# Attention scores in pairs of heads on two 64-row tiles, q and k in two fp32r parts

## What was changed

Scores are computed for two heads at a time, one in rows 0 to 63 and one in rows 64 to 127, into two neighbouring banks. q and k are kept in two fp32r parts (three products, 48 rows, and two rows for the maximum) in place of three bf16 parts (six products, 96 rows, and three rows). A quad has 6 units in place of 12, each over two banks, and M and S units share three pairs of banks. The mask is added by two half-height matmuls per head. Stack loads are 8 DMAs in place of 12, place_max is two in place of one, and their order on SyncE's queue is place_max of quad g, then the load of quad g+4 after the S units of quad g. The loops over batches are unrolled; x is loaded once; the bias of the output projection is added to it during projection.

```diff
-K_PARTS = (0, 0, 1, 1, 0, 2)
-Q_PARTS = (0, 1, 0, 1, 2, 0)
-NP_ = len(K_PARTS)
-SR = NP_ * DH
-SM = SR + 3
+NPART = 2
+SR = (NPART + 1) * DH
+HIGH_AT = (0, 1)
+SM = SR + NPART
+HALF = P // 2
+PAIRS = QH // 2
...
-        qk_parts = nc.dram_tensor("qk_parts", [2, 3, QUADS * QH * DH, S], BF16, kind="Internal").ap()
+        qk_parts = nc.dram_tensor("qk_parts", [2, B, H, DH, NPART, S], F32, kind="Internal").ap()
...
+        m_parts = sb("m_parts", [P, P], F32R)
+        m_rows = sb("m_rows", [NPART * QH * NT, P], F32R)
...
-        M_UNITS = [(i, h, n) for i in range(NT) for n in (2 if i < NT // 2 else 1,) for h in range(0, QH, n)]
-        S_UNITS = [(j, h, n) for j in range(NT) for n in (1 if j < NT // 2 else 2,) for h in range(0, QH, n)]
+        M_UNITS = ((3, 0, 1), (3, 1, 1), (2, 0, 1), (2, 1, 1), (1, 0, 2), (0, 0, 2))
+        S_UNITS = ((0, 0, 1), (0, 1, 1), (1, 0, 1), (1, 1, 1), (2, 0, 2), (3, 0, 2))
         U = len(M_UNITS)
-        SLOTS = 3
-        STEPS = NQ * U
-        assert STEPS % SLOTS == 0
-        S_LAST = {max(u for u in range(U) if S_UNITS[u][0] == j): j for j in range(NT)}
-        M_TURN, S_LAG, V_LAG = 17, 22, 16
-        PV_LAG, O_COPY, O_TURN = S_LAG + 4, S_LAG + 15, S_LAG + 17
-        def item(b, s, lag):
-            d, n = divmod(s - lag, STEPS)
-            if isinstance(b, int) and not 0 <= b + d < B:
-                return None
-            if lag == 0 and d < 0:
-                return None
-            return b + d, n
+        UNITS = U * QUADS
+        S_LAG, M_TURN, V_LAG = 2 * U, U + 2, 2 * U - 2
+        S_DONE = {1: 0, 3: 1, 4: 2, 5: 3}
+        PV_STEPS = {S_LAG + 4: 0, S_LAG + 6: 1, S_LAG + 7: 2, S_LAG + 8: 3}
+        O_COPY, O_TURN, O_KEEP = S_LAG + 9, S_LAG + 10, S_LAG + 11
+        STEPS = UNITS + O_KEEP - U + 1
+        def m_slot(s):
+            return 2 * (2 * s % 3)
+        def s_slot(s):
+            return 2 * ((2 * s + 1) % 3 if s < UNITS else 1 + s % 2)
+        def unit(s, lag=0):
+            return divmod(s - lag, U) if 0 <= s - lag < UNITS else None
+        def quad_at(s, lag):
+            return (s - lag) // U if (s - lag) % U == 0 and 0 <= s - lag < UNITS else None
...
+        def batches(turn, project):
+            turn(0)
+            turn(1)
+            for b in range(B):
+                project(b)
+                if b + 2 < B:
+                    turn(b + 2)
...
+            def load_x(b):
+                sp.dma_start(xb[:, b * NT:(b + 1) * NT], x[b * NT:(b + 1) * NT].rearrange("n p c -> p n c")
+                             ).then_inc(x_loaded[b], 16)
...
-            def load_stack(b, q):
-                wait(sp, scored, U * (NQ * b + q - NQ + 1))
-                for t in range(NP_):
-                    for side, st, which in ((0, q_st, Q_PARTS), (1, k_st, K_PARTS)):
-                        src = qk_parts[side, which[t], bass.ds((NQ * b + q) * qk_rows, qk_rows)]
-                        sp.dma_start(st[q][t * DH:(t + 1) * DH], src.rearrange("(h d) n -> d h n", h=QH)
+            for b in range(1, B):
+                load_x(b)
+            def store_batch(b):
+                for m in range(4):
+                    heads = slice(m % 2 * (H // 2), (m % 2 + 1) * (H // 2))
+                    sp.wait_ge(low_made, 4 * b + m + 1)
+                    sp.dma_start(qk_parts[m // 2, b, heads].rearrange("h d t n -> (h d) t n"), parts[m].bitcast(F32)
+                                 ).then_inc(parts_stored[m], 16)
+            def load_stack(g):
+                b, q = divmod(g, NQ)
+                wait(sp, scored, U * (g - NQ + 1))
+                for side, st in ((0, q_st[q]), (1, k_st[q])):
+                    for f in range(2):
+                        heads = slice(q * QH + f * PAIRS, q * QH + (f + 1) * PAIRS)
+                        both, to = qk_parts[side, b, heads], HALF * f
+                        sp.dma_start(st[to:to + NPART * DH].bitcast(F32), both.rearrange("h d t n -> (d t) h n")
                                      ).then_inc(stack_loaded[q], 16)
-            def place_max(b, q):
-                sp.wait_ge(m_copied, NQ * b + q + 1)
-                sp.dma_start(q_st[q][SR:SM].rearrange("p h n -> p (h n)"), m_rows[:]).then_inc(m_placed, 16)
-            for i in range(AR):
-                sp.wait_ge(parts_stored[i], 16 * (B - 3))
-            load_stack(0, 0)
-            store_batch(B - 2)
-            load_stack(0, 1)
+                        sp.dma_start(st[to + NPART * DH:to + SR].bitcast(F32),
+                                     both[:, :, HIGH_AT[side]].rearrange("h d n -> d h n")
+                                     ).then_inc(stack_loaded[q], 16)
+            def place_max(g):
+                sp.wait_ge(m_copied, g + 1)
+                for f in range(2):
+                    to, n = HALF * f + SR, NPART * PAIRS * NT
+                    sp.dma_start(q_st[g % NQ][to:to + NPART].rearrange("p r n -> p (r n)").bitcast(F32),
+                                 m_rows[n * f:n * (f + 1)].bitcast(F32)
+                                 ).then_inc(m_placed, 16)
...
+            for b in range(B - 1):
+                store_batch(b)
+            sp.wait_ge(ones_rows, NQ)
+            for m in range(4):
+                sp.wait_ge(parts_stored[m], 16)
+            load_stack(0)
+            load_stack(1)
             store_batch(B - 1)
-            for i in range(AR):
-                sp.wait_ge(parts_stored[i], 16 * B)
+            load_stack(2)
+            load_stack(3)
             sp.wait_ge(template_made, 2)
-            def fill(b):
-                n = -(-RT // B)
-                first = RT - n if isinstance(b, int) and b == B - 1 else b * n
-                assert (B - 1) * n <= RT
-                for dst, w in ((rows_in, D), (rows_rest, RW)):
-                    rows = dst[bass.ds(first * P, n * P)].rearrange("(t p) c -> p t c", p=P)
-                    sp.dma_start(rows, template[:, 0:w].unsqueeze(1).broadcast_to([P, n, w])).then_inc(zero_rows, 16)
-            def stacks(b):
-                for q in range(NQ):
-                    if q < 2:
-                        load_stack(b, q + 2)
-                    elif not (isinstance(b, int) and b == B - 1):
-                        load_stack(b + 1, q - 2)
-                    place_max(b, q)
-                fill(b)
-            stacks(0)
-            with sp.Fori(1, B - 1) as b:
-                stacks(b)
-            stacks(B - 1)
+            for g in range(QUADS):
+                if g % NQ == 0 and g:
+                    for m in range(4):
+                        sp.wait_ge(parts_stored[m], 16 * min(g // NQ + 2, B))
+                place_max(g)
+                if g + NQ < QUADS:
+                    load_stack(g + NQ)
+                if g % NQ == 2:
+                    fill(g // NQ)
...
-            def middle(b):
-                for m in range(4):
-                    pool.wait_ge(rest_made, 4 * b + m + 1)
-                    pool.tensor_tensor(parts[m][:, 1], rest[m], zeros[:, 0:1].broadcast_to([P, S]),
-                                       ALU.add).then_inc(mid_made, 1)
...
+                pool.wait_ge(x_turned, b + 1)
                 some = xb[:, b * NT:(b + 1) * NT]
                 pool.tensor_tensor(some, some, bo[:].unsqueeze(1).broadcast_to([P, NT, D]), ALU.add).then_inc(xb_made, 1)
...
-                    act.activation(qk32[m], ps[:, 2 + m], ACT.Identity, bias=bqk[:, m:m + 1]).then_inc(qk_read, 1)
+                    act.wait_ge(qk_projected, 4 * b + m + 1)
                     wait(act, parts_stored[m], 16 * b)
-                    act.activation(parts[m][:, 0], ps[:, 2 + m], ACT.Identity, bias=bqk[:, m:m + 1]).then_inc(qk_read, 1)
-            batches(act, high_parts, project)
+                    act.activation(parts[m][:, HIGH_AT[m // 2]], ps[:, 2 + m], ACT.Identity, bias=bqk[:, m:m + 1]).then_inc(high_made, 1)
...
+                    wait(act, pv_done, NT * (g - 1) + j + 1 if g else 0)
+                    dst = probs[j].rearrange("p (f r) n -> p f r n", f=2)[:, :, r:r + n].rearrange("p f r n -> p f (r n)")
+                    act.activation(dst, ps[:, s_slot(s):s_slot(s) + 2, 0:n * w], ACT.Exp, scale=SCALE).then_inc(exped, 1)
...
+                    v.scalar_tensor_tensor(parts[m][:, 1 - high], ps[:, 2 + m], bqk[:, m:m + 1], parts[m][:, high].bitcast(F32),
+                                           ALU.add, ALU.subtract).then_inc(low_made, 1)
...
+                    nm = negmax[g % 2][:].rearrange("p (f r t) -> p f r t", f=2, r=PAIRS)
+                    src = ps[:, m_slot(s):m_slot(s) + 2, 0:n * w]
+                    if n == 1:
+                        v.tensor_reduce(nm[:, :, r, i:i + 1], src, AX_X, ALU.max, negate=True).then_inc(max_found, 1)
...
+                        pe.wait_ge(stack_loaded[q], 16 * 8 * (g // NQ + 1))
+                    if unit(s - 2, S_LAG):
+                        pe.wait_ge(exped, s - 2 - S_LAG + 1)
+                    else:
+                        wait(pe, max_found, s - 2)
```

(184 more changed lines are left out.)

181 lines of the change are left out of this document (57 added, 124 removed).

## The program it belongs to

```python
q, k, v = (split_heads(x @ w + b) for w, b in ((w_q, b_q), (w_k, b_k), (w_v, b_v)))
scores = einsum('bhsd,bhtd->bhst', q, k) / 4          # causal: -inf above the diagonal
out = einsum('bhst,bhtd->bhsd', softmax(scores), v)
x = layernorm(x + merge_heads(out) @ w_o + b_o)
# a shared SwiGLU of width 704, and one of 7 experts chosen per token by a router
x = layernorm(x + 0.5 / total * shared(x) + p / total * expert[sel](x))
```

## Baseline

| | |
|---|---|
| Time, median of three | 957.87 us |
| Profiled execution | 954.57 us, span 952.8 us |
| Mean granted clock of TensorE | 0.979 of full speed |
| PE busy | 880.1 us, 92% |
| DVE busy | 613.2 us, 64% |
| ACT busy | 549.7 us, 58% |
| POOL busy | 473.3 us, 50% |
| From 30 to 95 us (projection) | PE busy 57.83 of 65 us, DMA share 0.77 |
| From 95 to 105 us (into attention) | PE busy 4.86 of 10 us |
| From 240 to 400 us (attention) | PE busy 153.99, DVE 122.35, ACT 107.78 of 160 us, DMA share 0.46 |

### Profiler output for the unedited kernel

How to read it: one execution, slowest core, us unless ns; L and a number is a source line. 1 busy time by engine, 2 the same in 40 slices (tenths; PEclk the granted TensorE clock), 3 DMA queues, 4 the chain that set the end, 5 groups by cost and what they waited for, 6 DMA issues and landing times.

```text
span 952.8 us, 21646 instructions
## 1 busy us (share of the span) xinstructions
PE 880.1 (92%) x6355; PEld 681.7 (72%) x6355; DVE 613.2 (64%) x1337; ACT 549.7 (58%) x1007; POOL 473.3 (50%) x723
## 2 busy tenths in 40 slices
PE   5988789999999999989897999999899999999993
PEld 5877344545544554459886888888799999999992
DVE  5888976877777877648745456444356656566552
ACT  4655166766766666778832333333267777777772
POOL 3445443444444544499005668311558178078751
PEclk9999899999999999999998999999999999999997
DMA  6778564535446256110001234101441432211420
GB/s 213 237 241 226 152 171 132 140 87 138 132 91 151 86 137 137 25 56 2 1 1 61 89 122 133 51 23 40 160 137 38 139 112 88 101 45 35 143 95 13
DMA packets 82158, 99.69 MB, mean 105 GB/s; under 512 B 12461, under 2 KB 77742, under 8 KB 81072
## 3 DMA queue, kind: packets, MB, share of 16 engines
q1 hardware_dynamic: 76048, 68.42, 26.4%
q0 software_dynamic: 6048, 30.45, 9.0%
HBM read 62.70 MB, written 36.51 MB: 104 GB/s over the span
## 4 chain that ended last, share of the span: by engine, by line
PE 73%; issue 8%; SPq 5%; DMA 5%; POOL 3%; DVE 3%; ACT 1%; POOLq 0%; DVEq 0%; ACTq 0%
PE ps L1341 15%; PE ps L1273 12%; PE ps L1211 7%; PE ps L1182 6%; PE ps L1197 6%; SPq L445 4%; DMA arena<-m_rows 3%; PE ps L1351 3%; PE ps L1352 3%; PE ps L1326 3%; POOL arena L551 3%; PE ps L1145 2%; PE ps L1354 2%; PE ps L1183 2%; PE ps L1297 2%
## 5 line engine op out<-in xcount | busy, mean ns | idle before, releaser
L913 DVE TENSOR_REDUCE negmax<-ps 128x1 f32<-128x384 f32 (+3 forms) x384 | 212.8, 598 | 66.8 <-PE ps L1183 66.1
L750 ACT ACTIVATE arena<-ps 128x512 f32<-128x512 f32 (+2 forms) x384 | 177.8, 530 | 71.8 <-PE ps L1197 70.1
L1182 PE MATMUL ps<-arena 96*128 96x384 bf16 (+3 forms) x512 | 142.8, 306 | 6.4 <-issue 5.1
L1197 PE MATMUL ps<-arena 99*128 99x256 bf16 (+3 forms) x512 | 132.2, 301 | 15.1 <-DMA arena<-m_rows 14.5
L1341 PE MATMUL ps<-w_split,xh 128*128 x456 | 125.6, 384 | 0.3 <-issue 0.3
L1273 PE MATMUL ps<-sx_hi,w_split 128*128 128x512 f32 x320 | 102.0, 401 | 9.3 <-DVE sx_lo L992 9.3
L1183 PE MATMUL ps<-mask_q,ident_bf 128*128 128x128 bf16 x512 | 104.3, 223 | 0.0
L1211 PE MATMUL ps<-arena 128*32 128x512 f32 (+3 forms) x1024 | 95.9, 446 | 1.3 <-POOL arena L608 1.3
L1341 PEld LDWEIGHTS ps<-w_split,xh 128*128 128x128 f32 x456 | 83.1, 190 | 13.1 <-issue 0.5
L1182 PEld LDWEIGHTS ps<-arena 96*128 96x128 bf16 x512 | 49.5, 98 | 50.1 <-DVE negmax L913 31.0
L606 POOL TENSOR_TENSOR idle<-zeros 128x1 f32<-128x1 f32 x128 | 24.7, 193 | 114.4 <-ACT arena L750 108.5
(11 more groups left out here) (183 smaller groups left out, 2163.1 us busy)
## 6 DMA issues: line engine op xcount, KB each, us to landing
arena<-qk_parts SPq DMA_DIRECT2D x384, 64.0 KB, 2.8
raw<-in_w_sets POOLq DMA_DIRECT2D x7, 2176.0 KB, 9.0
qk_parts<-arena SPq DMA_DIRECT2D x32, 384.0 KB, 2.6
arena<-in_x SPq DMA_DIRECT2D x16, 512.0 KB, 5.2
rows_rest<-template SPq DMA_DIRECT2D x8, 645.0 KB, 6.2
rows_in<-template SPq DMA_DIRECT2D x8, 640.0 KB, 3.4
arena<-rows_rest SPq DMA_DIRECT2D x38, 129.0 KB, 2.1
arena<-rows_in SPq DMA_DIRECT2D x38, 128.0 KB, 2.2
```

What stands on the lines that cost most here:

```text
L750: act.activation(probs[j][:, h:h + n], ps[:, 3 + t[1] % SLOTS, 0:n * w].rearrange("p (h n) -> p h n", h=n), ACT.Exp, scale=SCALE).then_inc ...
L913: v.tensor_reduce(nm[:, h:h + n, i:i + 1], ps[:, t[1] % SLOTS, 0:n * w].rearrange("p (h n) -> p h n", h=n), AX_X, ALU.max, negate=True).th ...
L1182: pe.matmul(dst, q_st[q][0:SR, h0 + a, i * P:w], k_st[q][0:SR, h0 + a, 0:w], start=True, stop=False)
L1197: mm = pe.matmul(ps[:, 3 + t[1] % SLOTS, a * w:(a + 1) * w], k_st[q][0:SM, h0 + a, j * P:(j + 1) * P], q_st[q][0:SM, h0 + a, j * P:S], sta ...
```

## Expected

Attention, TensorE-bound before at about 9.9 us a quad, would wait on SyncE's queue order: 28 x 14 + 30 = 422 us against 317, 105 more, less 15 for projection and some 5 for bias adds; predicted 1035 us, range 980 to 1080.

## On the chip

Run time went up by 33.8%.

The kernel after took 1280.33 us (median of four, 1279.45 to 1280.83) against 957.36 us: 1.3376 times the time before, 95% interval 1.3341 to 1.3412. The forecast had the sign and the place, but not the size: 1035 us, at most 1080. Some executions of a kernel are slower, at a lower granted clock; comparisons go by the others, and where a profile caught a slow one (968.41 us, the kernel with the load behind the next place_max) its rows are read only for the order of the queue and for stretches at the full clock.

A forecast was written before the change was run, and what follows sets the result against it.

The forecast's parts named there:

- the sign and the place: Whole kernel: slower, chance 0.87 (faster 0.10, within 0.5% 0.03), decided in attention by the order on SyncE's queue.
- the queue: Attention, SyncE's queue: place_max stands behind the load of quad g+4, so about 7.8 us a quad nearly nothing else runs.
- the clock: TensorE in attention: its clock may fall in the gaps, which adds a little; no number given.
- a quad's work: Attention after the wait: five steps priced by VectorE and ScalarE, 5.5 to 7 us; M and S units cost TensorE half.
- the five steps behind a wait: Attention: two-bank units, about 1.2 us on VectorE and 1.0 on ScalarE, chained over three bank pairs, 5.5 to 7 us.
- a quad without a wait: Attention's last four quads, which have no loads: 7 to 8 us each.
- a single distance of 9.9: Attention in the kernel before: TensorE-bound period of about 9.9 us a quad, the distance between two place_max issues.
- 422 and 317: Attention in all: 28 x 14 + 30 = 422 us after, against 32 x 9.9 = 317 before.
- in place of 14: Attention's period for 28 quads: 13 to 15 us each, entered in the sum as 14.
- in place of 30: Attention's last four quads, without loads: 7 to 8 us each, entered in the sum as 30 us.
- The 20 us credited to projection and the bias adds: Savings: 15 us for projection with the earlier start of attention, some 5 for bias adds leaving the way after attention.

## Afterwards

### Why the prediction was right on the cause and wrong on the size

**Main cause.** The kernel is slower because one DMA changed its place in SyncE's queue. The DMA that puts the maximum of quad g+1 into the stack (place_max) stands behind the eight loads for quad g+4, and these wait for the last S unit of quad g (a quad is four heads of one batch; its S units are the scores with a key in each partition, from which the maximum is subtracted). TensorE can't start the S units of quad g+1 without it: it stood idle 28 times, 197.7 us in all, and each time came out at half clock. With the load moved behind the next place_max and nothing else changed, the kernel took 954.45 us in place of 1280.33. With place_max issued from ScalarE's queue and the loads left where they were it took 971.98. The same order put into the kernel before took that from 962.42 to 1247.53 us.

**The step that was right: the queue.** The prediction read from the program's order that the last S unit, the loads, the maximum and the next S unit follow one on the other, and priced it at 7.8 us from the kernel before: eight issues of 0.48 us, one of up to 0.8 us, 3.15 us of landing. The trace has 3.6 us of load issues and 7.1 us a wait. With matmuls of ones run through the waits, so that the clock stayed up, the kernel took 1150.72 us; that puts the waits at about 181 us. The Trainium skill, in "DMA: Bandwidth & Descriptors", section "Anatomy of one DMA — SWDGE (gpsimd) path", says that DMA engines do not wait on semaphores and that the wait sits on the issuing sequencer; the section is on DMAs that GpSimd issues. This trace fits it for SyncE's queue too: the maximum had been copied to its rows by 432.45 us, but place_max was issued only at 442.80, right behind the last load at 442.19.

**The step that failed: the clock.** The prediction said that the clock may fall in the gaps, "which adds a little", and put no number on it. It added about 145 us, 5.2 us a quad: with the matmuls of ones in the waits the granted clock was 0.98 in place of 0.58 and the kernel took 129.6 us less, though these matmuls made the waits 15 us longer in all. In the changed kernel TensorE was idle for 5.5 to 11.1 us each time, came out at 1.2 GHz of its 2.4, and did nearly the whole quad, 14 us, at that speed. The Trainium skill, "TensorE: Matmul & The Clock Gate", section "HAM oscillation — how this bites in real kernels", describes a kernel whose wait for a DMA drops TensorE to half speed in each turn of its loop. This case agrees, 28 times, with 0.50 granted in the microsecond ahead of the S unit and in the 4 us behind its start.

**Why the clock cost so much here.** After its longer waits the kernel before, with the same queue order, was back at full clock in about 4 us; the changed one needed about 14. Twelve 128x128 matmuls of 512 columns put right behind the wait brought the full clock within 5 us, and the rest of the quad then ran in 9.0 us; the total, 1276.93 us, stayed the same in spite of them. So behind these waits the change's own matmuls brought the clock back later than full ones did. Which of them are to blame was not separated: new in the change are the score matmuls of 48 and 50 rows and the masks of 64 rows, while the products with v on 32 columns also stand in the kernel before, where the clock came back early. Nor is the 14 us fixed: with place_max issued from ScalarE's queue the changed kernel had one such wait, of 6.4 us, and its clock was back in about 8 us; why was not tested.

**The other step that failed: a quad's work.** The prediction gave the five steps behind a wait 5.5 to 7 us and a quad without a wait 7 to 8. It took two heads side by side to be half of TensorE's columns, and so priced the steps by the chain of VectorE and ScalarE. At full clock the work behind the wait took 9.0 us, and TensorE was busy for 8.70 of these 8.98 us, VectorE for 5.37 and ScalarE for 5.49: the path is TensorE's. With the order mended a quad took 9.3. The kernel before takes 9.0 us where no fill stands in between, and 9.34 on average over 19 quads; the prediction had taken a single distance of 9.9. So attention gained nothing from the halved columns. Four quads at full clock, of the kernel before and then of the changed kernel with the order mended (window; busy us and instructions of TensorE, its weight loads, VectorE, ScalarE, GpSimd; granted clock):

```profile
208.80:246.00 37.20, 36.16 (x342) 19.18 (x340) 28.71 (x57) 25.28 (x56) 17.27 (x52) 1.00 0.46 121
```

```profile
186.63:223.89 37.26, 35.03 (x404) 18.69 (x405) 26.38 (x33) 23.33 (x32) 15.02 (x43) 1.00 0.42 122
```

The change has more matmuls (404 against 342), its weight loads take nearly as long as before (18.69 us against 19.18), and TensorE is busy for nearly the same time. That the smaller matmuls and their weight loads ate what the columns saved is argued from these rows and not shown by a run.

**The sum again.** The prediction's own terms add up to 957.87 + 105 - 20 = 1043 us, not to the 1035 it named. From the start of the first S unit to the end of the last, attention took 629 us in after and 300 us in before, where the prediction had 422 and 317. In after, 28 quads took 21.2 us each in place of 14: 5.2 us for the clock, and 9.0 us of work in place of about 6.2, less 0.7 us by which the wait was shorter. The last four took 36.5 us in place of 30. That makes attention 329 us longer and not 105. The 20 us credited to projection and the bias adds were too much: the first S unit starts at 109.5 us in place of 114.4, 5 us earlier, and behind attention nothing moved by more than 2 us. So 957.87 + 329 - 5 = 1282 us, against 1280 measured.

### What to carry to other kernels

In a queue that one engine issues in order, look at each transfer that the compute needs next and at what the entries ahead of it wait for; a prefetch that waits for a buffer to come free must not stand ahead of it. Price an idle gap of TensorE twice, once for the gap and once for the work behind it at half clock, and look at whether that work is of a kind that brought the clock back in the trace. Halved columns are no halved time: take a quad's time from the distance between the same event of many quads, and what the new form costs from rows of that form.

### What the runs showed of the hardware that was not expected

- With matmul records over the whole of TensorE's time from 402 to 414 us in after, the granted clock stayed at 0.50 all the while. A busy TensorE in the page is no sign of a full clock.
- An fp32r weight load of 48 rows took 185 ns at full clock (280 at half), a bf16 one of 96 rows 97 ns at full clock.
- A load DMA took 0.42 to 0.43 us of SyncE's queue, with 128 KB or with 64 (the first of eight 0.33 us). When the two stores of a fill, 1.3 MB in all, stood ahead of it, place_max took 3.8 to 4.6 us from the end of its second issue until it had landed; without them 1.9.
